# Selective scan: how the step sizes are laid out in DRAM and replicated into SBUF

## The diff under test

`d_dram` is stored with the channel modulo eight (c) outermost of a half, then the block (m), so that the rows of neighbouring blocks with the same c are adjacent. A half of `rep` was replicated by eight transfers, one for each c, each to 16 partitions; it is now replicated by two transfers to all 128 partitions, one for each pair of steps (units): a transfer takes two neighbouring blocks at a time, 2 KB in one run, four such runs per partition. Each pair has its own semaphore, is issued when the two units that read it last are done, and is waited for by its own units. The save of `delta` becomes two transfers, one for each half; the replication of C becomes one transfer with a broadcast source in place of eight.

```diff
+PAIRS = KS // 2
...
-        d_dram = nc.dram_tensor("d_dram", [2, DI, L], FP32).ap()
+        d_dram = nc.dram_tensor("d_dram", [2, CH, C8, MB, L], FP32).ap()
...
-        rep_in = [sem(f"rep_in{h}") for h in range(CH)]
+        rep_in = [[sem(f"rep_in{h}{k}") for k in range(PAIRS)] for h in range(CH)]
         WEIGHTS = 8
-        FULL = 16 * C8
...
                 def save_c(q):
                     sp.wait_ge(dbc_ok, q + 1)
-                    after(sp, c_in, FULL * (q - 1))
+                    after(sp, c_in, 16 * (q - 1))
                     sp.dma_start(c_dram[q % 2], dbc[DB:DA]).then_inc(c_saved, 16)
 
                 def spread_c(q):
 
                     sp.wait_ge(c_saved, 16 * (q + 1))
-                    after(sp, c_in, FULL * q)
+                    after(sp, c_in, 16 * q)
                     after(sp, prod_ok, UNITS * (q - 2))
-                    for c in range(C8):
-                        sp.dma_start(c_rep[c::C8, q % 3], c_dram[q % 2]).then_inc(c_in, 16)
+                    sp.dma_start(c_rep[:, q % 3], c_dram[q % 2].unsqueeze(1).to_broadcast([DS, C8, L])).then_inc(c_in, 16)
 
                 def save_delta(q):
                     sp.wait_ge(delta_ok, q + 1)
                     after(sp, decay_ok, UNITS * (q - 1))
-                    sp.dma_start(d_dram[q % 2].rearrange("(h p) t -> p h t", p=P), delta[:]).then_inc(d_saved, 16)
-
-                def spread_delta(q, h):
-
-                    if h == 0:
-                        sp.wait_ge(d_saved, 16 * (q + 1))
-                    after(sp, decay_ok, UNITS * (q - 1) + KS * (h + 1) if q else 0)
-                    rows = d_dram[q % 2].rearrange("(h m c) t -> h c m t", m=MB, c=C8)
-                    for c in range(C8):
-                        sp.dma_start(rep[c::C8, h], rows[h, c].unsqueeze(0).to_broadcast([DS, MB, L])).then_inc(rep_in[h], 16)
+                    for h in range(CH):
+                        sp.dma_start(d_dram[q % 2, h].rearrange("c m t -> m c t"), delta[:, h]).then_inc(d_saved, 16)
+
+                def spread_delta(q, h, k):
+
+                    if h == 0 and k == 0:
+                        sp.wait_ge(d_saved, 16 * CH * (q + 1))
+                    after(sp, decay_ok, UNITS * (q - 1) + KS * h + 2 * (k + 1) if q else 0)
+                    sp.dma_start(rep[:, h].rearrange("p (j k e) t -> p k j (e t)", j=CT, k=PAIRS)[:, k],
+                                 d_dram[q % 2, h].rearrange("c (j k e) t -> k c j (e t)", j=CT, k=PAIRS)[k].unsqueeze(0).to_broadcast([DS, C8, CT, 2 * L])).then_inc(rep_in[h][k], 16)
 
                 for s in range(FIRST, ALL):
                     if (q := due(s, -8)) is not None:
-                        spread_delta(q, 0)
+                        spread_delta(q, 0, 0)
+                    if (q := due(s, -6)) is not None:
+                        spread_delta(q, 0, 1)
                     if (q := due(s, -13)) is not None:
                         save_c(q)
                     if (q := due(s, -4)) is not None:
-                        spread_delta(q, 1)
+                        spread_delta(q, 1, 0)
+                    if (q := due(s, -2)) is not None:
+                        spread_delta(q, 1, 1)
                     if (q := due(s, -10)) is not None:
                         spread_c(q)
                     if (q := due(s, -9)) is not None:
                         save_delta(q)
...
                     if n == 0:
-                        pool.wait_ge(c_in, FULL * (q + 1))
+                        pool.wait_ge(c_in, 16 * (q + 1))
...
-                    act.wait_ge(rep_in[h], FULL * (q + 1))
+                    act.wait_ge(rep_in[h][ks // 2], 16 * (q + 1))
...
-                    after(dve, d_saved, 16 * q)
+                    after(dve, d_saved, 16 * CH * q)
```

## The program it belongs to

```python
def _L1_attn_ref(x, W_in, conv_w, conv_b, W_x, W_dt, b_dt, A_log, Dp, W_out):
    ...                                   # D_INNER = 256, D_STATE = 16, DT_RANK = 64
    delta = jax.nn.softplus(delta @ W_dt.T + b_dt)
    A = -jnp.exp(A_log)
    deltaA = jnp.exp(delta[..., None] * A)
    BX = delta[..., None] * Bm[:, :, None, :] * xc[..., None]

    def combine(e1, e2):
        a1, x1 = e1
        a2, x2 = e2
        return (a1 * a2, a2 * x1 + x2)
    _, hs = jax.lax.associative_scan(combine, (deltaA, BX), axis=1)
    y = jnp.einsum('bldn,bln->bld', hs, Cm) + Dp * xc
    out = y * jax.nn.silu(z) @ W_out.T
    return out
```

## Where the time went without the edit

| | |
|---|---|
| median of 3 runs | 2587.28 us (2575.85 to 2589.97) |
| profiled execution: time / span | 2585.81 us / 2584.1 us |
| busy over the span: PE, DVE, ACT, POOL | 85%, 79%, 71%, 61% |
| decays of the scan stage, first to last | 1318.6 to 2222.3 us |
| `rep<-d_dram` issues | 512 of 256 KB, median 7.7 us to landing |
| `d_dram<-delta` issues | 32 of 256 KB, median 5.0 us to landing |

### Its profile

One profiled execution on the slowest core, in us unless ns is written; L12 is line 12 of the kernel. 1 busy time (PEld: TensorE's weight loads), 2 busy tenths in 40 slices (PEclk: granted clock), 3 DMA queues, 4 the chain that ended last, 5 costly groups with the idle time before them and its releaser, 6 DMA issues. The chain is left out here.

```text
span 2584.1 us, 62714 instructions
## 1 busy us (share of the span) xinstructions
PE 2184.7 (85%) x22913; PEld 1490.0 (58%) x22913; DVE 2050.3 (79%) x4720; ACT 1842.6 (71%) x5097; POOL 1587.7 (61%) x1218
## 2 busy tenths in 40 slices
PE   6999999999999999899657888788788877457675
PEld 4666666666666666599635555555555555235554
DVE  4777777777778777667679898889889888789995
ACT  4777777787777777656558998999899898323232
POOL 3344444444444455334668889788888888747775
PEclk9999999999999999999879899899999989767788
DMA  3010111111100111223277888878888888300000
GB/s 91 19 23 20 23 23 23 23 23 23 23 19 14 23 26 24 84 79 95 83 140 153 161 168 166 167 153 167 168 160 165 170 168 156 62 0 17 13 17 21
DMA packets 291699, 203.45 MB, mean 79 GB/s; under 512 B 88865, under 2 KB 286018, under 8 KB 291394
## 3 DMA queue, kind: packets, MB, share of 16 engines
q1 hardware_dynamic: 287298, 191.06, 36.0%
q0 software_dynamic: 4096, 8.40, 1.1%
HBM read 167.38 MB, written 31.98 MB: 77 GB/s over the span
## 5 line engine op out<-in xcount | busy, mean ns | idle before, releaser
L1253 POOL TENSOR_TENSOR hs<-hs,c_rep 128x1024 f32<-128x1024 f32 x256 | 602.0, 2366 | 103.2 <-DVE hs L1463 98.8
L1463 DVE TENSOR_TENSOR_SCAN hs<-decay,ps_bx 128x1024 f32<-128x1024 f32 x256 | 580.6, 2274 | 39.9 <-PE ps_bx L1606 24.4
L518 ACT ACTIVATE probs<-neg_s,neg_max 128x256 f32<-128x256 f32 x1024 | 511.9, 502 | 68.0 <-DVE neg_max L609 67.6
L1391 ACT ACTIVATE decay<-rep,a_sb 128x255 f32<-128x255 f32 x1024 | 431.6, 497 | 116.6 <-DMA rep<-d_dram 99.3
L609 DVE CUSTOM_DVE_ANT_0 neg_s<-clipped,ps_rel 128x256 f32<-128x256 f32 x1024 | 368.9, 416 | 170.5 <-DVE clipped L598 140.1
L1606 PE MATMUL ps_bx<-ident_s,w_bx 128*128 128x128 f32 x2048 | 293.4, 290 | 184.2 <-ACT w_bx L1380 114.8
L526 ACT COPY probsT<-ps_T 128x512 f32<-128x512 f32 x512 | 294.8, 576 | 165.4 <-PE ps_T L771 165.4
L598 DVE TENSOR_SCALAR clipped<-ps_qk 128x1024 f32<-128x1024 f32 x256 | 312.0, 1219 | 89.8 <-PE ps_qk L747 85.2
L1606 PEld LDWEIGHTS ps_bx<-ident_s,w_bx 128*128 128x128 f32 x2048 | 248.1, 149 | 233.1 <-ACT w_bx L1380 130.9
L747 PE MATMUL ps_qk<-kT,arena 64*128 64x256 f32 x2048 | 293.8, 406 | 5.5 <-DVE clipped L598 3.5
L758 PE MATMUL ps_rel<-rel_sb,arena 64*32 64x256 f32 x8192 | 281.9, 383 | 5.9 <-POOL arena L422 5.9
(11 more groups left out here) (257 smaller groups left out, 3848.5 us busy)
## 6 DMA issues: line engine op xcount, KB each, us to landing
rep<-d_dram SPq DMA_DIRECT2D x512, 256.0 KB, 7.7
q_c<-q_dram SPq DMA_DIRECT2D x512, 8.0 KB
d_dram<-delta SPq DMA_DIRECT2D x32, 256.0 KB, 5.0
rows_by_expert<-cum SPq DMA_DIRECT2D x20, 256.0 KB, 2.3
rows<-rows_by_expert SPq DMA_DIRECT2D x20, 256.0 KB, 2.8
outputs_by_expert<-y_st SPq DMA_DIRECT2D x20, 256.0 KB
arena<-in_moe_packed_w SPq DMA_DIRECT2D x1, 4624.0 KB, 15.5
x_st<-in_attn_x SPq DMA_DIRECT2D x32, 128.0 KB, 2.1
```

Of the source, the lines that this page charges most:

```text
L518: last = nc.scalar.activation(probs[:, u % 2, n], neg_s[:, u % 2, n], ACT.Exp, scale=-1.0, bias=neg_max[:, u % 2, n:n + 1], accum_out=row_ ...
L1253: nc.gpsimd.tensor_tensor(hs[:, g % HB], hs[:, g % HB], c_rep[:, q % 3].unsqueeze(1).to_broadcast([P, CT, L]), ALU.mult).then_inc(prod_ok, 1)
L1391: last = nc.scalar.activation(decay[:, g % 4, j, 1:], rep[:, h, 4 * j + ks, 1:], ACT.Exp, scale=a_sb[:, 2, at:at + 1])
L1463: nc.vector.tensor_tensor_scan(hs[:, g % HB].rearrange("p j t -> p (j t)"), decay[:, g % 4].rearrange("p j t -> p (j t)"), ps_bx[:, g % 2] ...
```

## Expected

ScalarE, waiting for replicated step sizes, was taken to bound the scan stage. Of 99 us about 35 return: rounds of 26.2 us, 2.0 less, times 32 is 64; 2587 - 64 is 2523, taken as 2525 us, range 2492 to 2565.

## Timing with the edit

The edit saved 3.3% of the run time.

The changed kernel takes 2499.61 us, the kernel before 2584.69 us in the same comparison: a ratio of 0.9673 (95% interval 0.9643 to 0.9703), about 85 us less. The profiled execution took 2496.72 us, its span 2494.7 us.

The account below looks back on a forecast made before the run.

Parts of the forecast that it names:

- What bounds the stage: Scan stage: ScalarE sets the pace, its round filled by waits for replicated step sizes, 99.3 us in 31 waits.
- same toll of 3.2 us: Scan stage: 31 of the 32 sequences each pay the same ScalarE wait for replicated step sizes, 3.2 us.
- The reason given for the wait: Save of step sizes stands behind eight issues of C; one issue lets it leave about 5.5 us earlier.
- Refill after two units: Replicated step sizes: a quarter is refilled once two units have read it, landing during two units (7 us) of compute.
- The 1 MB of a quarter: Replication of step sizes: a quarter's 1 MB should land in some 6 us.
- Longer runs should ease the DMA: Replication: 2 KB runs in place of 1 KB should ease the floor of about 24.5 us per round.
- about 24 us of DMA work per round: Scan stage: DMA engines 85 to 86% busy, 24 us per round, with bytes unchanged at 4 MB of replication.
- The 35 us that were to come back: Scan stage: about 35 of the 99 us return as waits between ScalarE, VectorE and GpSimd.
- The way it could have been slower: Wider transfers cost a fifth more per byte, 29 us of DMA per round: about 2610 us; chance of slower 0.07.

## Looking back

### Why the prediction was right, and where its steps missed

The forecast was 2525 us with a range of 2492 to 2565 and a chance of 0.84 that it gets faster. Measured were 2499.61 us, 85 us less (ratio 0.9673, 0.9643 to 0.9703).

**What bounds the stage: right.** The forecast read ScalarE as the engine that sets the pace, filled up by its waits for the replicated step sizes, 99.3 us in all. The changed kernel has 3.7 us of them, and ScalarE is busy 99.5% of a steady stretch where it was 89 to 92%. That 31 sequences pay the same toll of 3.2 us was wrong: one of the 31 waits, ahead of the stage's first decays, was 13.99 us; the others make 85.3 us, 2.8 each.

**The main cause: the replicated step sizes of a half land sooner, and ScalarE waits for a quarter only.** The round before was a loop: from the first decays (ScalarE's exponentials) of a sequence to the issue of the save of the next one's step sizes, from there to the start of their replication, from there to the first decays of the next sequence. One turn measured 9.61 + 3.50 + 14.96 = 28.07 us, and the last leg is the 2 MB of half a sequence. The new layout alone, with eight transfers per half (each to 16 partitions, called narrow here) and everything else as before but the save in two transfers, took 2518.33 us against 2581.63 (0.9753, 0.9736 to 0.9769), 63 of the 85 us; in it only the last leg was a gain, 12.92 us for 14.96, and the median 256 KB landed in 5.8 us for 7.7. Layout, one wide transfer (to all 128 partitions) per half and a single transfer of C, but still whole halves, took 2511.70 us. Going from halves to quarters gave the last 12 us, and it was the smaller wait that gave them: with both quarters held back until all four units were done the kernel took 2498.91 us.

**The reason given for the wait: wrong.** The forecast said that the save of the step sizes stood behind eight issues of C, and that one issue in their place would gain about 5.5 us a round, more than the wait. With that part alone the kernel took 2567.79 us against 2581.63 (0.9943, 0.9927 to 0.9960), 14 of the 85 us. In one turn the save left 4.9 us sooner, but from its issue to the next replication it took 8.31 us for 3.50: that replication started 12.99 us after the first decays for 13.11. What the save waits behind is bytes. With both quarters of a half issued together after four units, and all else as in the changed kernel, the save left at the same point of the round (4.25 us after the first decays for 4.26), but the next replication started 8.06 us after it for 3.38, and the median save landed after 7.7 us for 2.8. Nor was the late start what cost: in that run the replication started 12.31 us after the first decays, and the kernel still took 2498.91 us. Putting C back to eight transfers in the changed kernel left the time as it was, 2497.59 us, but it delayed the save by 0.8 us only.

This agrees with the Trainium skill, "DMA: Bandwidth & Descriptors", section "Queues, rings and completion order": all copies that SyncE issues share one ring on each DMA engine, whose descriptors are consumed in ring order, and the increment of a semaphore lands only after every earlier write of that engine. An earlier issue behind megabytes thus buys little; the trace agrees, with a median save that lands 7.7 us after its issue behind 2 MB issued together, for 2.8.

**Refill after two units: right that it is done, worth nothing.** The run that put the gate back to four units costs nothing measurable (2498.91 us against 2499.61 in another comparison, intervals of the ratios 0.9666 to 0.9698 and 0.9643 to 0.9703). The 1 MB of a quarter, put at some 6 us, took 7.7 us in the median from issue to landing, and there was room for it.

**Longer runs should ease the DMA: right in direction, left out of the sum.** The forecast kept the bytes and about 24 us of DMA work per round, and used this as a floor only. It was the largest term. Bytes per second over DMA share is 165 / 0.86 = 192 GB/s before and 184 / 0.85 = 216 after; the DMA work of a steady round is 0.85 of 25.27 us, 21.5 us. But length is only part: with 1 KB runs and rows 2 KB apart, narrow transfers took 2550.53 us, for 2518.33 with 16 KB runs and 2581 to 2585 in the kernel before with rows 8 KB apart.

The Trainium skill, the same page, section "Why small descriptors are slow (HBM only)", says that each packet costs about 3 cycles beside one cycle per 32 bytes. An estimate from it: 1 KB in 35 cycles for 32, 9% over a long run. The time to landing of wide halves agrees (13.3 us with 1 KB runs, 12.3 with 16 KB, 8%). Their busy time per byte grew more (178 GB/s at a share of 0.95 for 184 at 0.84, 17%), and the narrow transfers of the kernel before took 7.7 us for 5.8, 33%; there the measurement decides.

**The 35 us that were to come back: the mis-sized term.** The forecast took a third of the 99 us to return as waits between the three engines, for a round of 26.2 us, 64 us less from the first decays to the last. They did not return: ScalarE's waits for the scan are 20.3 us for 17.3 before, a steady round is 25.27 us, and the three engines run at 99.5, 97.6 and 95.7%. From the first decays to the last 75.6 us went (903.7 to 828.1 us), 11.6 more than forecast. The rest of the 25 us by which the time is below the forecast comes from a term that it didn't have: the stretch of 904 us that it divided by 32 begins at the first decays, and these start 13.8 us earlier (1304.8 for 1318.6 us). The wait ahead of them fell from 13.99 to 3.66 us; it was 10.4 us with the layout alone and 8.4 with whole halves in wide transfers. The remaining 3.5 us lie ahead of that wait and weren't traced to the change.

**The way it could have been slower: did not occur.** The forecast's slower case, 2610 us, wanted a fifth more DMA time per byte in the wide transfers; it fell by about a tenth (216 GB/s for 192 per share).

**What stays open.** Whether quarters alone would have sufficed in the old layout, as eight narrow transfers of 128 KB each, wasn't tried. So the layout is shown to be worth 63 us by itself, but not to be needed beside the quarters. Why rows 8 KB apart cost more, and why quarters in 1 KB runs had a lower DMA share than those in 2 KB runs at the same bytes a second (0.78 for 0.86), isn't explained.

### What to carry to other kernels

Where a wait ends with a DMA, follow the loop through one whole turn and time each leg from its first issue to its last landing; a leg whose issue order looks guilty may be waiting for the bytes of the transfers ahead of it, and then reordering issues gains little (14 of 85 us here). Lay out a scratch tensor in DRAM in the order in which it is read back, so that a read is one long run, and let the consumer wait for only as much as it needs first. Once the wait was gone, this pipeline with four buffers between its engines ran three of them above 95%, so taking off a third of the gain for their coupling was too much here; how many buffers that needs wasn't tried. And read the first wait of a stage apart from those of its rounds.

### What was not expected of the hardware

- Moving the same bytes, a round's replication had very different DMA shares by its shape: 1 KB runs gave 0.78 at 183 GB/s in quarters (transfers of 512 KB, rows of a transfer 4 KB apart), and 0.95 at 178 GB/s in whole halves of 2 MB with rows 2 KB apart.
- In one turn a save issued 4.9 us sooner took 4.8 us longer from its issue to the transfer that waits for it. Issued at the same point of the round, the median save landed after 2.8 us where the two quarters ahead of it were issued some 6 us apart, and after 7.7 us where they were issued together.
- TensorE's granted clock in the four stretches of 100 us from 1540 us on was 0.91 to 0.97 before and is 1.00 now (all of the time at the upper level, 2.4 GHz), with the same matmuls. TensorE is busy 85 to 86% of a stretch where it was 78 to 83%.

The stretch of the wide halves with 1 KB runs that the first point quotes:

```profile
1540.00:1640.00 100.00, 85.46 (x677) 59.28 (x670) 95.50 (x83) 96.79 (x222) 94.06 (x58) 0.98 0.95 178
```
